# Attention inputs of one graph and a seventh step of attention weights turned by DMA, with exact bank waits and listed orders

### Which function is being tuned?

```python
h = maximum(layernorm(x), 0)
q, k, v = heads(h @ Wq + bq), heads(h @ Wk + bk), heads(h @ Wv + bv)
scores = einsum('bhqd,bhkd->bhqk', q, k) / sqrt(32) + beta * adj
scores = where(adj > 0, scores, -9e15)
x = x + merge(einsum('bhqk,bhkd->bhqd', softmax(scores), v))
h = maximum(layernorm(x), 0)
for wl, bl, ws, bs, wr, br, g, beta in two_layers:
    delta = softmax(einsum('bid,bjd->bij', h, h) / sqrt(384)) * adj
    attn = delta / (sum(delta) + 1e-10)
    ctx = (attn*upper) @ (h@wl.T+bl) + diag(attn)*(h@ws.T+bs) + (attn*lower) @ (h@wr.T+br)
    h = maximum(layernorm(ctx) * g + beta, 0)
x = x + h
```

### What does the change do?

Graph 1's four `h1` tiles and its step 5 (units 20 to 23) are crossed: their high parts come from ScalarE, low parts from VectorE, the turn from a DMA transpose. GpSimd's list of low parts is the same, so step 5's are VectorE's; the step's `pv` becomes split f16. Crossed pieces take the six `nat` buffers in SyncE's order. Waits for a bank are exact: for the one engine that took the transpose, and for the last masked unit of that score bank. All orders and the banks are explicit lists, with the scores, masks and exponentials as pieces in them; the lists are new throughout.

```diff
--- before.py
+++ after.py
@@ -70,9 +70,7 @@
 PER = {"h1": T, "qk": 2 * C, "v": T, "tu": UNITS, "pv": STEPS, "ot": STEPS, "xt": LAYERS * T, "u": LAYERS * T,
        "pr": LAYERS * MATS * T, "wt": LAYERS * T, "cx": LAYERS * T}
 
-CROSSED = {"h1": set(), "xt": set(), "wt": {(0, 0), (0, 1), (0, 2), (0, 3), (0, 4), (0, 5), (0, 6), (0, 7), (1,
-    0), (1, 1), (1, 2), (1, 3), (1, 4), (1, 5), (1, 6), (1, 7)}, "steps": {(1, 0), (1, 2), (1, 4), (1, 6), (1,
-    8), (1, 10)}}
+CROSSED = {"h1": {(1, 0), (1, 1), (1, 2), (1, 3)}, "xt": set(), "wt": {(0, 0), (0, 1), (0, 2), (0, 3), (0, 4), (0, 5), (0, 6), (0, 7), (1, 0), (1, 1), (1, 2), (1, 3), (1, 4), (1, 5), (1, 6), (1, 7)}, "steps": {(1, 0), (1, 2), (1, 4), (1, 5), (1, 6), (1, 8), (1, 10)}}
 
 
 def is_crossed(kind, b, k):
@@ -85,167 +83,122 @@
-AHEAD = 2
-EXP_AHEAD = 0
...
-SLOTS = {}
-
-
-def put(kind, b, *slots, first=0):
-
-    for k, slot in enumerate(slots):
-        SLOTS[kind, b, first + k] = round(100 * slot)
-
-
...
-put("tu", 1, 49.04, 49.16, 52.05, 52.05, 52.91, 53.01, 58.14, 58.14, 58.19, 58.19, 61.06, 61.06, 62.61, 65,
-    66.09, 66.69, 67.21, 67.21, 67.21, 67.78, 69.8, 70.68, 71.16, 71.66, 71.66, 76.15, 76.15, 77.01, 79.93,
-    79.93, 79.93, 80.92, 80.92, 80.92, 83.54, 83.54, 87.29, 87.29, 88.97, 88.97, 88.97, 91.07, 92.7, 97.63,
-    97.63, 97.63, 97.63, 98.29)
-put("u", 1, 124.48, 124.48, 124.48, 126.12, 180.53, 180.65, 186.41, 186.41)
...
-def in_slots(engine):
-
-    def at(w):
-        return SLOTS[w] + lag(engine, w[0], w[1])
-
-    out = {}
-    for w in sorted(SLOTS, key=lambda w: (at(w), w)):
-        if engine != "pe" or w[0] in PER and not is_crossed(*w):
-            n, rest = divmod(at(w), 100)
-            out.setdefault((n, rest >= 50), []).append(w)
+def listed(text):
+    out = []
+    for token in text.split():
+        kind, b, span = token.split(".")
+        first, _, last = span.partition("-")
+        out += [(kind, int(b), k) for k in range(int(first), int(last or first) + 1)]
     return out
 
 
+PE_ORDER = """
+    h1.0.0-3 qk.0.0-1 v.0.0-1 sc.0.0 qk.0.2-3 sc.0.1 tu.0.0-1 qk.0.4 tu.0.2-4 sc.0.2 tu.0.5-7 v.0.2-3 tu.0.8
+    sc.0.3 tu.0.9-11 pv.0.0-1 sc.0.4 tu.0.12-14 qk.0.5 ot.0.0-1 tu.0.15 sc.0.5 tu.0.16 pv.0.2-3 tu.0.17-18
+    ot.0.2 tu.0.19-20 sc.0.6 tu.0.21-23 pv.0.4 ot.0.3 qk.1.0 sc.0.7 ot.0.4 tu.0.24 qk.1.1 tu.0.25-26 pv.0.5
+    sc.0.8 tu.0.27-30 ot.0.5 qk.1.2 tu.0.31 sc.0.9 tu.0.32-34 pv.0.6-7 sc.0.10 tu.0.35-37 qk.1.3 tu.0.38-40
+    sc.0.11 ot.0.6-7 pv.0.8-9 tu.0.41-43 ot.0.8 sc.1.0 ot.0.9 v.1.0 tu.0.44 pv.0.10 tu.0.45-47 ot.0.10 sc.1.1
+    pv.0.11 v.1.1-2 ot.0.11 qk.1.4 tu.1.4 qk.1.5 xt.0.0-1 sc.1.2 v.1.3 xt.0.2-3 tu.1.5 pr.0.0-1 u.0.0 tu.1.6
+    u.0.1-2 sc.1.3 tu.1.7 pr.0.2 u.0.3 pr.0.3-4 tu.1.12-13 pv.1.0-1 sc.1.4 pr.0.5-8 tu.1.14 pr.0.9-11 ot.1.0
+    tu.1.15 sc.1.5 ot.1.1 cx.0.0-1 sc.1.6 pv.1.2 cx.0.2-3 xt.0.4 sc.1.7 pv.1.3-4 ot.1.2 xt.0.5 pr.0.12 xt.0.6
...
+PE_BANKS = """
+    23672367 23672637 62737623 67273267 23732763 27623763 27627376 32763273 27267367 27623762 37362762 76723673
+    27632763 62732673 26732362 73627627 36273627 36273627 63763267 36276276 23732673 26732763 01245763 01257463
+    10263457 16302457 16302457 16302563 47120563 4712
+"""
+
+ACT_ORDER = """
+    wm.0.0 co.0.0 wm.0.1 h1.0.0-3 wr.0.0-1 qk.0.0-1 wm.0.3 xp.0.0-2 qk.0.2 xp.0.3 qk.0.3 tu.0.0 xp.0.4-5 tu.0.1
+    qk.0.4 tu.0.2 xp.0.6-7 tu.0.3 xp.0.8-9 tu.0.5-6 h1.1.0 xp.0.10 h1.1.1 tu.0.8 xp.0.11 tu.0.9 xp.0.12-14
+    pv.0.0 tu.0.10 pv.0.1 tu.0.11 h1.1.2-3 tu.0.12 tu.0.14 xp.0.15-18 qk.0.5 xp.0.19 tu.0.16 xp.0.20 pv.0.2-3
...
+    pv.0.8-9 tu.0.41-43 xp.0.44-47 xp.1.0 pv.0.10 tu.0.45-47 tu.1.0 xp.1.1 tu.1.1 mm.1.3 xp.1.2 pv.0.11 xp.1.3
+    vs.1.0 xp.1.4 wm.0.8 xp.1.5-6 tu.1.2 vs.1.1 qk.1.4-5 xt.0.0-1 xp.1.7 vs.1.2 xt.0.2 vs.1.3 tu.1.3 xt.0.3
+    xp.1.8 tu.1.5-6 tu.1.8 pr.0.0 xp.1.9 tu.1.9 xp.1.10-11 pr.0.1 xp.1.12 tu.1.10-11 xp.1.13 ex.0.0 xp.1.14-15
+    ex.0.1-3 pv.1.0 wt.0.0-1 tu.1.12 pv.1.1 tu.1.13 pr.0.3-4 wt.0.2-3 pr.0.6-7 pr.0.9-10 xp.1.16 tu.1.14-16
+    xp.1.17 tu.1.17 xp.1.18-19 tu.1.18-19 xp.1.20-22 tu.1.20-21 pv.1.2 xp.1.23-24 tu.1.22 xt.0.4 tu.1.23 xp.1.25
+    pv.1.3 xp.1.26-27 xt.0.5 pv.1.4 xt.0.6-7 tu.1.24-27 xp.1.28-30 pr.0.12-13 xp.1.31 ex.0.4-6 tu.1.28-29
...
+DVE_ORDER = """
+    la.0.0-3 lb.0.0-1 wm.0.0 lb.0.2 h1.0.0-1 lb.0.3 h1.0.2 wm.0.1 h1.0.3 la.1.0-3 qk.0.0-1 wr.0.0-1 ms.0.0-3
+    v.0.0-1 qk.0.2 ms.0.4-6 qk.0.3 ms.0.7 qk.0.4 tu.0.4 ms.0.8-10 tu.0.7 lb.1.0-1 ms.0.11 h1.1.0 v.0.2-3
+    ms.0.12-15 lb.1.2-3 h1.1.1 ms.0.16-18 tu.0.13 ms.0.19 h1.1.2 ot.0.0 tu.0.15 ot.0.1 h1.1.3 ms.0.20 qk.0.5
+    ms.0.21-23 tu.0.18-19 ot.0.2 ms.0.24-25 tu.0.23 ms.0.26-27 wm.0.4 ot.0.3-4 ms.0.28-30 qk.1.0 ms.0.31 tu.0.26
...
+    ex.0.0-3 pr.0.5 wt.0.0-2 pr.0.6 wt.0.3 pr.0.7 ms.1.16-17 pr.0.8-10 ms.1.18-19 pr.0.11 ot.1.0 ms.1.20 wd.0.2
+    ot.1.1 ms.1.21 wd.0.3 ms.1.22 cx.0.0 ms.1.23 la.0.8 cx.0.1 la.0.9 ms.1.24-25 tu.1.20-21 ms.1.26-27 lb.0.8-9
+    cx.0.2-3 la.0.10 xt.0.4 la.0.11 lb.0.10 ot.1.2 xt.0.5 lb.0.11 pr.0.12 tu.1.22-23 xt.0.6-7 pr.0.13 ms.1.28-30
+    ot.1.3 u.0.4 ms.1.31 u.0.5 pr.0.14 ot.1.4 u.0.6 ms.1.32 u.0.7 ex.0.4 pr.0.15 ex.0.5-6 ms.1.33 wt.0.4
+    pr.0.16-17 wt.0.5 ms.1.34-35 pr.0.18 ex.0.7 ms.1.36 ot.1.5 pr.0.19 ms.1.37-39 pr.0.20-21 wt.0.6-7 pr.0.22
...
+POOL_ORDER = """
+    la.0.0-3 wv.0.0 mk.0.0-2 la.1.0-1 mk.0.3 la.1.2-3 wm.0.3 ot.0.0-2 wm.0.4 ot.0.3-4 wm.0.5 ot.0.5 wm.0.6
+    mk.1.0 wm.0.7 ot.0.6-8 mk.1.2 ot.0.9-10 tu.1.0 la.0.4 tu.1.1 la.0.5 vs.1.0 ot.0.11 la.0.6-7 wm.0.8 tu.1.2-3
+    vs.1.1-3 mk.1.3 tu.1.8-9 pr.0.0-1 tu.1.10-11 pr.0.3-4 pr.0.6-7 wd.0.0 pr.0.9-10 wd.0.1 tu.1.16-19 ot.1.0
+    la.0.8-11 tu.1.24 ot.1.1-2 tu.1.25-27 ot.1.3 pr.0.12 ot.1.4 pr.0.13 pr.0.15 tu.1.32 pr.0.16 tu.1.33 wd.0.4
...
+SP_ORDER = """
+    hw.0.0-1 hv.0.0 hr.0.0 hm.0.0 x1.0.0 hr.0.1 hm.0.1 hb.0.0 wl.0.3 hm.0.2-3 wl.0.4 h1.1.0-1 wl.0.5 h1.1.2-3
+    rw.0.0 wl.0.6-7 ad.0.0 wl.0.8 tu.1.0-3 tu.1.8-11 wt.0.0-3 tu.1.16-27 wt.0.4-5 tu.1.32 ad.1.0 tu.1.33
+    wt.0.6-7 tu.1.34-35 tu.1.40-43 wt.1.0-7
+"""
+
+ORDER = {"pe": listed(PE_ORDER), "act": listed(ACT_ORDER), "dve": listed(DVE_ORDER), "pool": listed(POOL_ORDER),
+         "sp": listed(SP_ORDER)}
+
+
 def place_banks():
 
-    table, ring = {}, {b: None for b in SIDE_BANKS}
-    tail = False
-    for w in sorted((w for w in SLOTS if w[0] in PER and not is_crossed(*w)), key=lambda w: (SLOTS[w], w)):
-        if not tail and SLOTS[w] >= 100 * (B * UNITS + 1):
-
-            tail = True
-            ring |= {b: "scores" for b in SCORE_BANKS}
-        bank = min(ring, key=lambda x: (free_from(ring[x]), x))
-        table[w] = (bank, ring[bank])
-        ring[bank] = w
+    table, before = {}, {b: "scores" if b in SCORE_BANKS else None for b in range(8)}
+    pieces = [w for w in ORDER["pe"] if w[0] != "sc"]
+    for w, digit in zip(pieces, "".join(PE_BANKS.split())):
+        bank = int(digit)
+        table[w] = (bank, before[bank])
+        before[bank] = w
     return table
 
 
-def free_from(before):
-
-    if before is None:
-        return -100000
-    return 100 * B * UNITS if before == "scores" else SLOTS[before] + round(100 * HELD[before[0]])
-
-
 def place_natural():
 
-    order = sorted((w for w in SLOTS if is_crossed(*w)), key=lambda w: (SLOTS[w] + lag("sp", w[0], w[1]), w))
+    order = [w for w in ORDER["sp"] if is_crossed(*w)]
     return {w: (i % NAT_RING, i // NAT_RING) for i, w in enumerate(order)}
 
 
-def arrange():
-    global ORDER, BANKS, NATURAL, SLOT_RANGE
-    ORDER = {engine: in_slots(engine) for engine in ("pe", "act", "dve", "pool", "sp")}
-    every = [n for order in ORDER.values() for n, _ in order]
-    SLOT_RANGE = range(min(every), max(max(every), B * UNITS + 1) + 1)
-    BANKS = place_banks()
-    NATURAL = place_natural()
-
-
-arrange()
+BANKS, NATURAL = place_banks(), place_natural()
 
 
 VECTOR_TAKES = [{4, 7, 13, 15, 18, 19, 23, 26, 31, 35, 39, 44}, {4, 7, 18, 33}]
@@ -307,16 +258,6 @@
 def split_graph(b):
 
     return any((b, k) in CROSSED["steps"] for k in range(STEPS))
-
-
-def bank_due(before):
-
-    if before == "scores":
-        return [("masked", B * UNITS)]
-    kind, b, k = before
-    if kind == "tu":
-        return [(f"pt_ready_{name}", takes(b, k, v)) for v, name in enumerate(("act", "dve")) if takes(b, k, v)]
-    return [(f"emptied_{kind}", turned_to(kind, b, k))]
 
 
 def build(nc, x, adj, weights, rows, cols, beta, heads, out):
@@ -544,9 +485,10 @@
 
                 bank, before = BANKS[kind, b, k]
                 if before == "scores":
-                    pe.wait_ge(masked, B * UNITS)
+                    pe.wait_ge(masked, B * UNITS - G + SCORE_BANKS.index(bank) + 1)
                 elif before and before[0] == "tu":
-                    wait_taken(pe, before[1], before[2])
+                    vector = taken_by_vector(before[1], before[2])
+                    pe.wait_ge(pt_ready[vector], takes(before[1], before[2], vector))
                 elif before:
                     pe.wait_ge(emptied[before[0]], turned_to(*before))
```

(91 more changed lines are left out.)

36 lines of the change are left out of this document (15 added, 21 removed), and 11 rows, old and new, of the table LAGS.

### What does the profiler show before the change?

One profiled execution on the slowest core, in us unless ns is written; L12 is line 12 of the kernel. 1 busy time (PEld: TensorE's weight loads), 2 busy tenths in 40 slices (PEclk: granted clock), 3 DMA queues, 4 the chain that ended last, 5 costly groups with the idle time before them and its releaser, 6 DMA issues.

```text
span 283.6 us, 7390 instructions; the slowest of 8 cores (279.5 to 283.6 us)
## 1 busy us (share of the span) xinstructions
PE 265.4 (94%) x2611; PEld 169.4 (60%) x2611; DVE 243.7 (86%) x675; ACT 180.6 (64%) x432; POOL 175.6 (62%) x218
## 2 busy tenths in 40 slices
...
GB/s 154 320 295 48 2 6 165 2 15 191 41 284 185 186 2 74 39 127 62 146 7 37 113 59 161 84 39 124 139 1 2 48 101 3 0 0 60 77 125 111
DMA packets 51716, 25.77 MB, mean 91 GB/s; under 512 B 43104, under 2 KB 49504, under 8 KB 51552
## 3 DMA queue, kind: packets, MB, share of 16 engines
...
...
## 4 chain that ended last, share of the span: by engine, by line
PE 82%; DVE 6%; DMA 4%; POOL 3%; issue 2%; ACT 1%; SPq 0%; DVEq 0%; ACTq 0%
PE ps L558 35%; PE ps L564 15%; PE ps L659 11%; PE ps L632 7%; PE ps L674 6%; PE ps L619 5%; DMA wt<-nat 2%; DMA x_res<-in_x 2%; PE ps L607 1%; PE ps L683 1%; PE ps L625 1%; DVE xn L897 1%; DVE ln_st L872 1%; POOL wd L536 1%; DVE xn L893 1%
## 5 line engine op out<-in xcount | busy, mean ns | idle before, releaser
L703 ACT ACTIVATE sp<-sp,neg_max 128x512 f32<-128x512 f32 x96 | 69.2, 727 | 7.1 <-DVE neg_max L841 6.9
L558 PE MATMUL ps<-w,ht 128*128 128x384 f16 x432 | 73.5, 326 | 0.0
L841 DVE CUSTOM_DVE_ANT_0 sp<-ps,maskb 128x512 f32<-128x512 f32 x96 | 63.5, 685 | 6.6 <-PE ps L674 2.9
L558 PEld LDWEIGHTS ps<-w,ht 128*128 128x128 f16 x432 | 42.0, 98 | 26.8 <-issue 0.6
L1123 POOL TENSOR_TENSOR w<-hf,w 128x384 f16<-128x384 f32 x32 | 31.0, 974 | 37.5 <-ACT w L794 37.3
L564 PE MATMUL ps<-ident,sp 128*128 128x128 f32 x288 | 39.1, 280 | 0.0
L564 PEld LDWEIGHTS ps<-ident,sp 128*128 128x128 f32 x288 | 32.3, 142 | 7.0 <-issue 3.5
L719 ACT ACTIVATE pt<-ps 128x512 f32<-128x512 f32 x58 | 32.7, 600 | 1.8 <-PE ps L564 1.5
L1127 POOL TENSOR_TENSOR nat<-sp,nat 128x512 f16<-128x512 f32 x24 | 27.6, 1167 | 8.3 <-ACT nat L710 8.3
L659 PE MATMUL ps<-w,wt 128*128 128x384 f16 x144 | 27.0, 333 | 0.6 <-issue 0.5
L769 ACT ACTIVATE ht<-ps 128x384 f16<-128x384 f32 x16 | 7.5, 490 | 28.1 <-PE ps L564 28.1
(11 more groups left out here) (100 smaller groups left out, 508.3 us busy)
## 6 DMA issues: line engine op xcount, KB each, us to landing
...
```

Of the source, the lines that this page charges most:

```text
L558: last = nc.tensor.matmul(dst, left(c, a), right(c, b), start=(n == 0), stop=(n == len(terms) - 1))
L703: nc.scalar.activation(sp[:, r, :], sp[:, r, :], ACT.Exp, bias=neg_max[:, n:n + 1], scale=-1.0, accum_out=z_att[:, n:n + 1]).then_inc(expe ...
L841: nc.vector.tensor_tensor_reduce(sp[:, r, :], ps[:, SCORE_BANKS[n % G], :], maskb[:, t, :], -SCORE_SCALE, BIG, ALU.add, ALU.min, neg_max[: ...
```

### How fast was the old version?

| what | us |
|---|---|
| time, median of 3 runs | 283.03 (282.96 to 284.59) |
| profiled execution, span of the slowest core | 283.6 |
| TensorE busy (matmul) | 265.4 (94%) |
| VectorE busy | 243.7 (86%) |
| ScalarE busy | 180.6 (64%) |
| GpSimd busy | 175.6 (62%) |
| share of TensorE on the chain that ended last | 82% |
| DMA transposes into `pt`, 24, issue to landing (median) | 3.3 |
| DMA transposes into `wt`, 16, issue to landing (median) | 3.1 |

### Faster or slower?

Slower: a run takes 1.4% more time than it did.

The changed kernel took 288.39 us (median of 5, 286.48 and up), the kernel before 284.0 us in the same comparison: 1.0136 times as long, 95% interval 1.0082 to 1.019, which is 3.9 us. It is slower by 1.4%, where 279.9 us was forecast. One of its five runs, 309.76 us, had a much lower granted clock on part of one die; such runs are in the medians and not in the ratios.

What follows compares the result with a forecast made beforehand. The prediction took TensorE to bound the kernel until VectorE limits: 1.85 us for the inputs plus about half of the seventh step's 2.4 us, nothing for exact bank waits, about 3.1 us; 283.0 - 3.1 = 279.9 us, range 276.5 to 283.7.

Steps and rivals of the forecast that it cites:

- The new orders may give or take 2 us.: Whole kernel: the new lists of piece orders were allowed 2 us either way, with nothing in the sum.
- TensorE sets the pace, so matmul time taken away shortens the kernel.: 140 to 180 us: TensorE busy all 40 us, VectorE 38.2, so less matmul time shortens the kernel until VectorE limits.
- the seventh step's 2.4 us: Graph 1's step 5: 16 transposes, 2.2 us, and the product in split f16, 0.2 us; about half counted.
- 4.2 us off TensorE.: TensorE loses 16 attention-weight transposes (2.2 us), 12 input transposes (1.85 us) and 0.2 us of product.
- Low parts 0.7 us each.: VectorE gains four low parts of graph 1's attention weights, 0.7 us each, 2.8 us in all.
- The inputs' parts at the same cost, with no wait for a bank: Graph 1's input parts: same engines, about the same cost, no bank wait, so 1.85 us counted whole.
- The rival named, 286.5 us,: Twelve DMA transposes land late, VectorE's score masking waits for buffers, TensorE starves; slower by over 1% had chance 0.14.

### Why was the prediction wrong?

**The main cause of the slower time.** The new orders, which the forecast put at nothing in its sum, cost about 4 us, and the two crossings, which were to give 3.1 us, gave about nothing. With the new orders and exact waits kept and both crossings undone, the kernel took 291.2 us against 284.6 us for the kernel before. About 2.6 us of that are waits at places chosen for the test; the rest is the estimate of 4 us, and the changed kernel is 3.9 us slower than the kernel before. The crossings took 3.3 us of work off TensorE. On the median core 1.8 us of that went back as waits for VectorE's four new operations, and 0.8 us as a longer wait where graph 1's inputs now arrive by DMA; on the slowest core of the profiled execution the second was 4.7 us, with the slower clock behind it.

**"The new orders may give or take 2 us."** This step failed, and it is the largest miss: in the sum they stood for nothing. Three waits that they bring can be placed, 2.0 us together on every core. TensorE waits 0.7 us more in the stretch ahead of graph 1's score group 5, 0.8 us ahead of score group 6, which now runs before VectorE has done the masks that it waits for, and 2.29 us in place of 1.73 us ahead of graph 1's first context product. All three are there with both crossings undone, and none of them with the crossings alone in the old orders. Behind the last one the granted clock fell to 1.2 GHz for a while on 4 of 8 cores, which cost each of them 1.2 us more in the next stretch (3.6 against 2.3 us of waits); with both crossings undone it fell on 3 of 8. The old orders were no way out: with these and only the crossing the kernel took 295.7 us. There the turned inputs came 5.3 us too late, and the stretch with step 5 waited 6.9 us in place of 0.54.

**"TensorE sets the pace, so matmul time taken away shortens the kernel."** This step failed too. From 120 to 160 us TensorE was busy for all 40 us, but VectorE for 36.9, 3.1 us from the same state on an undisturbed core, and the change moved work from the first to the second. The forecast did say that VectorE would let only part of the gain through; it then booked half of the seventh step's 2.4 us, 1.2 us, as a gain. The step took 1.96 us of work off TensorE, product included, and its four low parts, 2.6 us on VectorE, brought 1.8 us of waits: with them left out, the waits in that stretch fell from 3.57 to 1.74 us and the kernel took 285.5 us (1.005 times the kernel before, in place of 1.0136). So the step gave 0.1 us. Having GpSimd write them (288.4 us), or putting VectorE's norms ahead of the masks (288.1 us), changed nothing beyond the noise.

**"4.2 us off TensorE."** A size missed: 3.27 us. The forecast divided a group's busy time by its count, 0.136 us a transpose, as the section on the profile before says to do. Starts lie 0.109 us apart within a piece; the record of a piece's last one is 0.27 us long and in part covers what comes next. The sixteen cost 1.74 us and not 2.2, the inputs' twelve 1.31 us and not 1.85; the product's 0.2 us was right.

**"Low parts 0.7 us each."** Right: 0.684 us each, 2.6 us for four.

**"The inputs' parts at the same cost, with no wait for a bank", so 1.85 us counted whole.** The engines' cost was right (0.546 us a low part), the wait was missed: the turned inputs may be written only when graph 0's last product has read the buffer, and then share the DMA queue with a 576 KB and a 1,920 KB load. TensorE waited 2.6 us on the slowest core, where the clock fell behind the wait, 0.6 us on core 2, nothing on core 0. With these inputs back on TensorE the kernel took 289.6 us, but 1.2 us of that are waits at the places chosen for the test, so that on balance these inputs gained next to nothing.

**The rival named, 286.5 us,** had the twelve DMA turns of three steps in a row landing late, so that VectorE's masks wait for their buffers. No such wait of any size is on record: the masks wait 0.2 us for a low part on the slowest core, and TensorE for none of these turns. That the time came out on the rival's side was luck and not its mechanism.

**What stays open.** About 2 of the new orders' 4 us are not placed, and 0.4 us of the waits in the stretch with step 5. The exact waits for banks came with the new orders in every run and were not tried apart. That undoing a crossing gives just the test's own waits back, one for one, is assumed.
